# A five-stage transformer kernel: the first stage's bias terms and key spans, and the order of the second retention's end

**Profile.** How to read it: one execution, slowest core, us unless ns; L and a number is a source line. 1 busy time by engine, 2 the same in 40 slices (tenths; PEclk the granted TensorE clock), 3 DMA queues, 4 the chain that set the end, 5 groups by cost and what they waited for, 6 DMA issues and landing times.

```text
span 299.6 us, 4937 instructions
## 1 busy us (share of the span) xinstructions
PE 252.9 (84%) x1892; PEld 178.5 (60%) x1892; DVE 189.7 (63%) x535; ACT 128.1 (43%) x274; POOL 42.2 (14%) x58
## 2 busy tenths in 40 slices
PE   8979696686775897879999689785587999999996
PEld 8445474554642546633449256344356899999995
DVE  5574667886744775589986576868747954614121
ACT  1433575792325110532330494667222574273331
POOL 4000000000020000855640100130304001000000
PEclk9975877997779589999999999997969799999999
DMA  7960000000397004000000000000000000000000
GB/s 220 315 240 0 0 3 3 0 2 2 82 433 328 0 3 140 2 0 0 0 0 2 2 2 2 1 2 0 3 1 0 0 2 0 2 1 18 2 0 18
DMA packets 5532, 13.74 MB, mean 46 GB/s; under 512 B 2177, under 2 KB 3585, under 8 KB 4866
## 3 DMA queue, kind: packets, MB, share of 16 engines
q1 hardware_dynamic: 4208, 10.73, 9.9%
q10 hardware_dynamic: 1298, 2.66, 2.7%
HBM read 13.13 MB, written 0.26 MB: 45 GB/s over the span
## 4 chain that ended last, share of the span: by engine, by line
PE 66%; DVE 19%; ACT 9%; issue 3%; POOL 2%; DVEq 0%; ACTq 0%; POOLq 0%
PE BK L2271 10%; PE BK L2286 10%; PE BK L2050 6%; PE BK L2154 3%; PE BK L1880 3%; PE BK L2127 3%; PE BK L2004 3%; PE BK L2244 2%; ACT WTF L740 2%; PE BK L2138 2%; PE BK L1824 2%; PE BK L1794 2%; PE BK L1821 2%; PE BK L2078 2%; PE BK L1989 2%
## 5 line engine op out<-in xcount | busy, mean ns | idle before, releaser
L2271 PE MATMUL BK<-XT,WTF 128*128 128x256 f32 x128 | 32.0, 397 | 0.0
L2286 PEld LDWEIGHTS BK<-WTF 128*128 128x128 f32 x256 | 30.9, 192 | 0.8
L2286 PE MATMUL BK<-WTF 128*128 128x128 f32 x256 | 31.0, 275 | 0.0
L2050 PE MATMUL BK<-XT,WTF 128*128 128x512 f32 x64 | 29.2, 596 | 0.3 <-DVE WTF L1375 0.2
L895 ACT ACTIVATE WTF<-BK 128x512 f32<-128x512 f32 x32 | 18.9, 597 | 24.3 <-PE BK L2271 24.1
L740 ACT ACTIVATE WTF<-BK 128x512 f32<-128x512 f32 x40 | 22.6, 600 | 8.7 <-PE BK L1863 8.5
L2271 PEld LDWEIGHTS BK<-XT,WTF 128*128 128x128 f32 x128 | 24.2, 199 | 3.2 <-ACT WTF L895 0.4
L1167 DVE TENSOR_SCALAR WTF<-WTF 128x512 f32<-128x512 f32 x40 | 16.8, 423 | 14.0 <-ACT WTF L740 13.6
L1668 DVE SCALAR_TENSOR_TENSOR X<-BK,CW,X 128x128 f32<-128x128 f32 x32 | 9.7, 346 | 24.7 <-PE BK L2286 24.7
L586 POOL TENSOR_TENSOR RSTD<-VE,MHALF 128x2 f32<-128x2 f32 x8 | 5.5, 701 | 124.8 <-DVE VE L984 124.8
L810 ACT ACTIVATE WTF<-BK,MN 128x128 f32<-128x128 f32 x64 | 17.9, 394 | 6.7 <-DVE MN L1413 6.7
(11 more groups left out here) (291 smaller groups left out, 462.1 us busy)
## 6 DMA issues: line engine op xcount, KB each, us to landing
WTF<-w_f_dram SPq DMA_DIRECT2D x2, 2048.0 KB, 15.5
WTF<-w_c_dram SPq DMA_DIRECT2D x1, 2048.0 KB, 8.8
decay<-c_decay_dram ACTq DMA_DIRECT2D x1, 1024.0 KB, 7.5
decay<-mask_q_dram SPq DMA_DIRECT2D x1, 1024.0 KB, 4.9
crows_sb<-c_rows_dram ACTq DMA_DIRECT2D x1, 544.0 KB, 8.3
w_e_sb<-w_e_dram SPq DMA_DIRECT2D x1, 480.0 KB, 3.8
w_b_sb<-w_b_dram SPq DMA_DIRECT2D x1, 384.0 KB, 4.9
WTF<-win_dram SPq DMA_DIRECT2D x1, 320.0 KB, 4.5
```

Of the source, the lines that this page charges most:

```text
L2050: ins = pe.matmul(hbank(u), w_c1[:, o:o + P], XT[:, :], start=True, stop=True)
L2271: ins = pe.matmul(lane_bank(h, 2 + p)[:, 256 * i:256 * i + 256], w_f1[:, o:o + P], XT[:, lane_cols(h)], start=True, stop=True)
L2286: ins = pe.matmul(lane_bank(h, e % 2)[:, i * P:(i + 1) * P], GT[:, e % 2, j, b * P:(b + 1) * P], w, start=(j == 0), stop=(j == 3))
```

**Timings so far.**

| | us |
|---|---|
| median of three runs (lowest, highest) | 299.55 (299.43, 301.64) |
| the profiled execution, its own time | 301.43 |
| span of that execution in the trace | 299.60 |
| PE busy / DVE busy / ACT busy / POOL busy | 252.9 / 189.7 / 128.1 / 42.2 |
| TensorE's mean granted clock, share of full speed | 0.909 |

**Reference program.**

```
x0 = floor(ix); dx = ix - x0
sk = 0.5*((1-dx)*K[x0] + dx*K[x0+1]);  sv likewise from V
ctx = softmax(Qh/sqrt(8) . sk) @ sv;   out = ctx @ Wo.T + bo
```

**Change tried.** Stage A's bias terms of keys, values and queries no longer come from a one-row f32 matmul. Four new DVE operations split the row, loaded on all partitions, into three bf16 terms on 96 partitions (ROW_3), behind the first norm and ahead of SEL; the matmul multiplies a bf16 tile `once`, which is 1 in rows 0, 32 and 64, with it. POOL now fills `once` and `rests` by seven memsets instead of a load. PE takes the query projection ahead of kv_windows(0), and kv_windows(1) behind the offsets. kv_windows(2) and (3) move to u = 2 and 7 (bank 5 for both), split(2) and (3) to u = 6 and 11; reach becomes five pieces of 256 columns at u = 16, 18, 21, 23, 26, and uncovered moves to u = 28. On ACT's queue the row's broadcast of 384 columns stands second, the single row last.

In stage E lane 0's pieces go ahead of lane 1's: the output projection of lane 0 ahead of project_keys(1), attended(0) ahead of looked_up(1), LN_E2 of lane 0 ahead of LN_E of lane 1, finished(0) ahead of choices(1), and 8 identity matmuls are added ahead of the LN_E2 transposes.

```diff
-            load(rests[:, :], t["c_rests"], "w_c")
+            pool.memset(rests[:, :], 0.0)
+            settle(pool.memset(once, 0.0))
...
+            settle(pool.memset(once[64:65], 1.0))
+            pool.sem_inc(consts_ready, 1)
             pool.memset(KVW[64:128, :, :, 0, :], 0.0).then_inc(consts_ready, 1)
...
             load(ident[:, :], t["c_ident"], "ident")
-            load(bias_row[:, :], t["rows"][:, 0:EARLY], "rows")
+            load(rows[:, 0:384], t["rows"][:, 0:384].to_broadcast([P, 384]), "rows")
             load(w_a[:, 384:768], t["w_a"][:, 384:768], "w_a")
...
+            load(bias_row[:, :], t["rows"][:, 0:EARLY], "bias_row")
...
             norm(LN_A, X, XH)
+            dve.wait_ge(loads["rows"], 16)
+            dve.wait_ge(consts_ready, 3)
+            settle(dve.tensor_copy(ROW_HI, rows[0:96, 0:384]))
+            settle(dve.scalar_tensor_tensor(out=ROW_REM, in0=ROW_HI, scalar=rests[:, 0:1], in1=rows[0:96, 0:384], op0=ALU.mult, op1=ALU.add))
+            settle(dve.tensor_copy(ROW_HI, ROW_REM))
+            dve.scalar_tensor_tensor(out=ROW_3, in0=ROW_HI, scalar=rests[:, 1:2], in1=ROW_REM, op0=ALU.mult, op1=ALU.add)\
+               .then_inc(a_row, 1)
             dve.wait_ge(loads["sel"], 16)
...
-        WBANKS = (3, 7, 4, 5)
+        WBANKS = (3, 7, 5, 5)
...
-                        if u in (1, 3):
-                            kv_windows(2 + u // 2)
+                        if u in (0, 2, 7):
+                            kv_windows((0, 2, 7).index(u) + 1)
...
+                    def reach(g):
+                        if g < 4:
+                            deviation[g] = mark(dve.tensor_tensor(by_b(DEV[:, g]), by_b(Y[:, g]), over(mid, B), ALU.subtract))
+                        if g:
+                            dve.wait_ge(dve_chain, deviation[g - 1])
+                            deviation[3 + g] = mark(dve.tensor_reduce(GNA[:, g - 1:g], DEV[:, g - 1], AX.X, ALU.max,
+                                                                      apply_absolute_value=True))
...
-                        if u == 3:
-                            split(2)
                         if u == 5:
                             queries()
-                        if u == 8:
+                        if u == 6:
+                            split(2)
+                        if u == 11:
                             split(3)
-                        if u == 18:
-                            reach()
-                        if u == 23:
+                        if u in (16, 18, 21, 23, 26):
+                            reach((16, 18, 21, 23, 26).index(u))
+                        if u == 28:
                             uncovered()
...
-                        pe.matmul(dst.rearrange("p (j n) -> p j n", j=2), ones[0:1, :],
-                                  bias_row[:, ROWS["bkv"]].unsqueeze(1).to_broadcast([1, 2, 2 * D]), start=True, stop=False)
+                        pe.matmul(dst.rearrange("p (j n) -> p j n", j=2), once,
+                                  ROW_3[:, 0:256].unsqueeze(1).to_broadcast([96, 2, 2 * D]), start=True, stop=False)
...
-                    kv_windows(0)
                     pe.wait_ge(loads["w_q"], 16)
                     pe.wait_ge(ln_xT, xT_count(LN_A))
                     pe.matmul(bank(1), wq, XT[:, :], start=True, stop=True).then_inc(a_q_ps, 1)
-                    kv_windows(1)
+                    pe.wait_ge(loads["w_a"], 16)
+                    pe.wait_ge(loads["win"], 16)
+                    pe.wait_ge(a_row, 1)
+                    kv_windows(0)
...
+                    kv_windows(1)
...
-                        if u in (1, 3):
+                        if u == 2:
                             pe.wait_ge(a_y, 3)
-                            kv_windows(2 + u // 2)
+                            kv_windows(2)
                         if u == 4:
                             queries()
+                        if u == 7:
+                            pe.wait_ge(kvw_ready, 3)
+                            kv_windows(3)
```

The orders of stage E, PE, DVE, ACT and POOL:

```diff
                     values(3)
-                    project_keys(1)
                     turn_context(0)
                     project_context(0)
+                    project_keys(1)
+                    stay_warm(3, 8)
+                    lane_norm_T(LN_E2, 0, 1)
                     lane_norm_T(LN_E, 1, 1)
-                    lane_norm_T(LN_E2, 0, 1)
                     ff_up(0)
...
                     divide(3)
+                    attended(0)
                     looked_up(1)
                     first_stats(1)
-                    attended(0)
+                    lane_norm(LN_E2, 0, CT)
                     lane_norm(LN_E, 1, X)
-                    lane_norm(LN_E2, 0, CT)
...
                     gated_q(1)
+                    finished(0)
                     choices(1)
-                    finished(0)
                     shares(1)
...
                     context(0)
+                    second_xT(0)
                     gate_xT(1)
-                    second_xT(0)
...
+                    lane_power(LN_E2, 0)
                     lane_power(LN_E, 1)
-                    lane_power(LN_E2, 0)
```

More of the change, by code:

```diff
@@ L266, in program @@
         DEV = first([P, 4, 256])
+        ROW_REM = first([P, 384])[0:96]
+        ROW_BF = first([P, 512]).bitcast(BF16)[0:96]
+        ROW_HI, ROW_3 = ROW_BF[:, 0:384], ROW_BF[:, 384:768]
+        once = ROW_BF[:, 768:896]
         ga = room(WTF, 20480)
@@ L399, in program @@
         loads = {n: sem("in_" + n) for n in (
-            "x", "ident", "rows", "crows", "cols", "w_q", "w_a", "win", "tail", "pos", "sel", "w_b", "w_c",
+            "x", "ident", "rows", "bias_row", "crows", "cols", "w_q", "w_a", "win", "tail", "pos", "sel", "w_b", "w_c",
             "w_c1", "w_d", "w_e", "w_f1", "w_f2", "decay", "flags")}
@@ L461, in program @@
         xT_count = lambda n: n + 1
-        lane_norms = [(LN_E, 0), (LN_E, 1), (LN_E2, 0), (LN_F, 0), (LN_E2, 1), (LN_F, 1)]
+        lane_norms = [(LN_E, 0), (LN_E2, 0), (LN_E, 1), (LN_F, 0), (LN_E2, 1), (LN_F, 1)]
         lane_at = {k: i for i, k in enumerate(lane_norms)}
@@ L475, in program @@
         value_bank = lambda b: bank((2, 3, 7, 7)[b])
-        DPROJ = (7, 8)
-        OPROJ, FPROJ = (9, 11), (10, 12)
+        DPROJ = (7, 9)
+        OPROJ, FPROJ = (8, 11), (10, 12)
         def sample_bank(n):
@@ L578, in _ @@
             pool.wait_ge(consts_ready, 2)
+            pool.memset(rests[:, :], 0.0)
+            settle(pool.memset(once, 0.0))
+            pool.memset(rests[32:64, 0:1], -1.0)
+            pool.memset(rests[64:96, :], -1.0)
+            pool.memset(once[0:1], 1.0)
+            pool.memset(once[32:33], 1.0)
+            settle(pool.memset(once[64:65], 1.0))
+            pool.sem_inc(consts_ready, 1)
             pool.memset(KVW[64:128, :, :, 0, :], 0.0).then_inc(consts_ready, 1)
-            pool.wait_ge(consts_ready, 3)
+            pool.wait_ge(consts_ready, 4)
             def power(n):
@@ L680, in _ @@
             load(cols[:, :], t["cols"], "cols")
-            load(rows[:, 0:EARLY], t["rows"][:, 0:EARLY].to_broadcast([P, EARLY]), "crows")
+            load(rows[:, 384:EARLY], t["rows"][:, 384:EARLY].to_broadcast([P, EARLY - 384]), "crows")
+            load(bias_row[:, :], t["rows"][:, 0:EARLY], "bias_row")
             def norm_T(n, bk):
@@ L1097, in queries @@
                         ins.then_inc(a_qq, 1)
-                    def reach():
-                        settle(dve.tensor_tensor(DEV.rearrange("p g (b n) -> p (g b) n", b=B), Y.rearrange("p g (b n) -> p (g b) n", b=B),
-                                          over(mid, 4 * B), ALU.subtract))
-                        settle(dve.tensor_reduce(VM[:, :], DEV, AX.XY, ALU.max, apply_absolute_value=True))
+                    deviation = {}
+                    def reach(g):
[5 more added lines that the diff above has]
+                                                                      apply_absolute_value=True))
                     def uncovered():
                         dve.wait_ge(loads["flags"], 64)
+                        dve.wait_ge(dve_chain, deviation[7])
+                        settle(dve.tensor_reduce(VM[:, :], GNA[:, :], AX.X, ALU.max))
                         settle(dve.tensor_reduce(FLA[:, 0:1], MKB[:, :, :], AX.XY, ALU.max, apply_absolute_value=True))
@@ L1826, in kv_windows @@
                         ins.then_inc(kvw_ps, 1)
-                    pe.wait_ge(loads["rows"], 16)
-                    pe.wait_ge(loads["w_a"], 16)
-                    pe.wait_ge(loads["win"], 16)
-                    kv_windows(0)
                     pe.wait_ge(loads["w_q"], 16)
@@ L1841, in _ @@
                         ins.then_inc(a_off_ps, 1)
+                    kv_windows(1)
                     def queries():
-                        pe.wait_ge(a_y, 2)
-                        pe.matmul(bank(6).rearrange("p (i n) -> p i n", i=4), ones[0:1, :],
```

(10 more changed lines are left out.)

3 lines of the change are left out of this document (1 added, 2 removed).

**Estimate beforehand.** It took PE at half clock in stage A and the seam's wait for DVE as the bounds. Gains of 8.7 and 3.3 make 12.0, from the median 287.6, with 0.6 taken back 288.2; own range 285.2 to 291.2, 8-in-10 range 284.2 to 293.4.

**After the run.** The edit saved 4.4% of the run time.

The changed kernel takes 287.78 (median of four runs, 285.69 to 290.48); four runs of the kernel before on the same chip have 300.6 (299.43 to 304.29). The ratio is 0.956, with a 95% interval of 0.942 to 0.971: faster, by some 12.8, where 11.4 were forecast (299.55 to 288.2).

A forecast was written before the change was run, and what follows sets the result against it.

The forecast's parts named there:

- Part 1: Stage A up to the first spread: positions(0) starts 1.0 earlier, first spread at 15.45 instead of 16.50.
- Part 2: First spread to first sample: DVE's 5.8 sets it, first sample at 21.5 instead of 31.12, 9.6 earlier.
- Part 3: Stage A's loop after the first sample: 0.6 and 0.3 paid back, so stage A ends 8.7 earlier.
- Part 4: The seam at stage E: lane 0 sent ahead, ff_up(0) at full clock, LN_F norm 3.3 earlier; bounds 0 and 5.5.
- The sum: Whole kernel: 8.7 + 3.3 = 12.0 gained, 287.6 from the median, 0.6 taken back: 288.2.
- The clock that still falls: Rival, stage A: 1.4 of idle PE still drops the clock, some 3.2 longer, 291.4; chance 0.19.
- The loop that eats the lead: Rival, stage A's loop: 2.5 + 1.6 paid in place of 0.9, 291.4 at full clock; chance 0.10.
- DVE as the bound of all of stage A: Rival: row terms 2.05, split(2) 2.5 and reach 1.6 join the path, 302.5; chance 0.03.
- The seam that gives nothing: Rival, stage E: choices(1) and the gates hold LN_F as before, 291.5; chance 0.05.
- The table switch that stalls ACT longer: Rival, seam: a switch costs the load's 1.28 a second time, gates and ff_down later, 289.5; chance 0.04.

The follow-up runs named there:

- e4: The kernel before with PE's pause ahead of the first spread filled by 8 identity matmuls, nothing else: 295.70, ratio 0.990.
- e5: The changed kernel with kv_windows(1) back ahead of the offsets, so that PE pauses about 2 again: 289.67.
- e3: The changed kernel with the old one-row f32 bias matmuls in the new places, without the four row operations, loads in the old order: 288.45.
- e1: The kernel before with the new order of stage E (the seam) alone, stage A as before: 294.70.
- e0: The changed kernel, unedited, run again in a second batch (also e0_changed): 289.97, ratio 0.969 against the kernel before.
- e7: The changed kernel without the eight identity matmuls ahead of the LN_E2 transposes: 290.56, ratio 0.970 against the kernel before.
- e8: The changed kernel with choices(1) back ahead of finished(0): 286.30, ratio 0.952 against the kernel before.
- e9: The changed kernel with lane 0's LN_F norm ahead of choices(1) and shares(1) on DVE: 289.44, ratio 0.969 against the kernel before.

**Why the prediction was right.**

**Part 1** held. The row operations ended at 9.17 (9.3 forecast), the bias term took 0.38 (0.3), the first spread came at 15.19 (15.45).

**Part 2** held in its size: first sample at 21.10 (21.5). DVE and ACT set the stretch, as reckoned. Its reason was half right, and its 9.6 of gain is in part luck of the execution. The clock stayed at 1.00 although PE paused 1.31 and, ahead of the sample, 1.56. But the prediction put the old fall down to the idle PE of 2.00 and counted the one-row matmuls as mere length. e4 has no such pause and falls, e5 has it and is back after 3.3, e3 has one-row matmuls elsewhere and doesn't fall. Nor are the 13.7 of half clock a property of the old order alone: e1 runs that order with two falls, together about half as long, and against it the first sample gains 6.4. What makes the clock fall in the old order stays open.

**Part 3** is the step that failed, by its sign: 0.6 + 0.3 were to be paid back, and in the profile 2.3 more were gained. The lead is 10.0 at the first sample, 10.3 at the fifth (32.20 against 42.53), 11.0 at the last (58.08 against 69.08) and 12.3 at the stage's end. split(2) did cost DVE its 2.0, but the stretch ran at 1.00 instead of 0.82; the stretch with reach in pieces has only 0.2 more of busy DVE (22.06 to 22.26), where 1.0 to 1.6 were reckoned. The tail behind the last sample, which the prediction didn't look at, takes 8.90 at a clock of 0.83 instead of 10.20 at 0.68. This part varies: in e0 the lead at the fifth sample is 9.8 and at the stage's end 10.7, still above the forecast 8.7. Against e1's stage A the lead grows as well, from 6.4 at the first sample to 8.9 at the end with the changed profile and 7.2 with e0's. So the 8.7 for all of stage A are near what e1 gives by two errors that cancel: the first sample gained less than 9.6, and the loop paid nothing back.

**Part 4** held: 17.02 against 17.2 forecast, and a rest of the span 3.4 shorter against 3.3. Its steps too: attended(0) 1.56 behind the divide (1.43), ff_up 2.06 earlier (2.0) and 2.76 long (2.6), finished(0) 5.47 earlier (5.5), and 1.99 of that given back to choices(1), from finished to the norm 4.31 instead of 2.32. e7 shows the cover at work; e8 shows that the move of finished ahead of choices gains nothing for the norm, which the prediction had reckoned too, since choices lies ahead of the norm in either order.

**The sum** came near because two deviations partly cancel. The profiles differ by 15.7, 3.7 more than the 12.0 reckoned, nearly all of it stage A's; but the profiled execution of after is among the fastest of its kernel and that of before lies above its median, so the medians differ by 12.8. The prediction saw this and took 0.6 back for it; e1's stage A, 3.4 shorter than the profiled one, says that more was due. The second batch has 8.8 between the medians (e0_changed), so a difference of 11.4 lies between the two that were measured.

**The rivals.** The clock that still falls: in the two profiles of the changed kernel it is full up to 31; it does fall in e5 for 3.3, where it costs 1.05 at the first sample and 0.3 at the end of stage A, a tenth of the 3.2 reckoned. The loop that eats the lead, and DVE as the bound of all of stage A, fell: DVE is busy 88% from the first sample to the fifth and 86% from there to the last, near the point where the second rival decides, but without loss. The seam that gives nothing fell with e1. The table switch that stalls ACT longer fell as well: the load stands in the middle of the path (204.53, 1.28, to 205.81) and the tanh gate starts at 205.84. No row here shows the drain of about 1380 ns that the Trainium skill (ScalarE: Activation LUTs, What ACT_TABLE_LOAD costs) states; in e9 too the first gelu follows 0.01 behind the end of its load (221.06 + 1.28, 222.35).

**What to carry to other kernels.**

Where the granted clock is low, don't look for the longest pause alone: here filling it did not keep the clock (e4), and the new places did with the old matmuls (e3). When one lane is sent ahead of the other, follow every queue to the first instruction that needs both: the norm that came 1.3 earlier (e9) met a routing that stood behind lane 1's work, and the end of its profile came later. Before a distance is put down to an edit, compare the clock of the stretch: e8's 2.25 lay ahead of the edited place. Profile a kernel more than once before reckoning from its slow stretches: 13.7 at half clock in one execution were about half of that in another. Add parts by distances inside the traces; totals of a kernel whose clock falls at other places from run to run scatter by more than such parts are worth.

**What the runs showed of the hardware.**

- A busy PE isn't enough for the clock: in e1 it was granted 0.50 at 25.20 to 28.20 with PE busy 3.00 of 3.00, and in e4 0.56 at 24 to 26 with PE busy 2.00 of 2.00, behind one-row f32 matmuls at 21.03 and 23.36. What exactly lets it fall there stays open, since e3 has such matmuls at 17.02 and 19.58 and keeps 1.00.
- Behind the same pause of 2.02 at the same place the clock fell in one profiled execution (e0_changed, 0.53 at 31.6 to 35.2) and not in another (the changed kernel's first).
- The same instructions were at half clock for 13.7 in a row in one execution (before, 0.50 at 18.20 to 31.90) and for two shorter spells in another (e1, 0.55 at 18.00 to 21.50, 0.97 at 21.50 to 25.00, 0.50 at 25.20 to 28.20).
- A bias of 512 columns as one bf16 matmul over 96 rows takes 0.38, as a one-row f32 matmul 1.12 at the same clock.
